# Index lookup of the chosen key pairs: coded difference and smallest absolute value in place of comparison, product and sum

**Trace summary.** One profiled execution on the slowest core, in us unless ns is written; L12 is line 12 of the kernel. 1 busy time (PEld: TensorE's weight loads), 2 busy tenths in 40 slices (PEclk: granted clock), 3 DMA queues, 4 the chain that ended last, 5 costly groups with the idle time before them and its releaser, 6 DMA issues. The chain is left out here.

```text
span 14324.7 us, 127441 instructions
## 1 busy us (share of the span) xinstructions
PE 9013.3 (63%) x33792; PEld 5752.2 (40%) x33792; DVE 8973.5 (63%) x27112; ACT 5477.8 (38%) x12847; POOL 8160.7 (57%) x8204
## 2 busy tenths in 40 slices
PE   5754456676657666676667766676666766443376
PEld 3432223453435433454334433454334444332254
DVE  2266664667756676667856676666756677666623
ACT  1123332445434443444434443344424444333321
POOL 0037774677547673677636774577736776577700
PEclk6575556555765567555765557555675557555566
DMA  0012222222122212222122222122122221222210
GB/s 17 3 41 56 60 54 62 62 66 62 43 64 68 66 49 52 62 68 63 48 57 64 64 60 59 49 68 67 50 56 59 67 64 40 70 72 67 55 37 9
DMA packets 839532, 787.77 MB, mean 55 GB/s; under 512 B 627218, under 2 KB 672115, under 8 KB 838724
## 3 DMA queue, kind: packets, MB, share of 16 engines
q0 software_dynamic: 262400, 537.92, 14.3%
q1 hardware_dynamic: 576358, 241.20, 7.1%
HBM read 688.05 MB, written 90.49 MB: 54 GB/s over the span
## 5 line engine op out<-in xcount | busy, mean ns | idle before, releaser
L1710 POOL DMA_INDIRECT rows<-in_k_table,gidx x8192 | 8153.0, 995 | 5428.9 <-issue 2423.6
L1695 ACT ACTIVATE rows<-rows,wnow 128x128 f32<-128x128 f32 x8192 | 2575.5, 389 | 1569.3 <-DMA rows<-in_k_table,gidx 1555.1
L725 PE MATMUL psum<-kT,qT 64*128 64x512 f32 (+11 forms) x2880 | 1649.4, 835 | 743.9 <-DVE part_max L827 664.7
L827 DVE CUSTOM_DVE_ANT_0 probs<-psum,strip 128x512 f32<-128x512 f32 (+5 forms) x1440 | 755.1, 543 | 1704.1 <-PE psum L725 1696.0
L738 PE MATMUL psum<-sb_c_ident,probs 128*128 128x128 f32 (+2 forms) x4320 | 1072.0, 381 | 626.6 <-ACT turned_probs L797 395.5
L797 ACT COPY turned_probs<-psum 128x512 f32<-128x512 f32 (+3 forms) x1152 | 545.3, 473 | 2066.5 <-PE psum L738 2064.8
L1828 DVE TENSOR_REDUCE kv_tile<-rows 128x128 f32<-128x1152 f32 x512 | 1080.9, 2111 | 313.3 <-ACT rows L1695 173.0
L738 PEld LDWEIGHTS psum<-sb_c_ident,probs 128*128 128x128 f32 (+2 forms) x4320 | 685.9, 208 | 1428.9 <-issue 999.0
L1831 DVE TENSOR_REDUCE rows<-rows 128x128 f32<-128x1024 f32 x512 | 969.2, 1893 | 273.0 <-ACT rows L1695 147.3
L752 PE MATMUL psum<-v_h,turned_probs 128*128 128x65 f32 x4608 | 977.2, 375 | 126.7 <-DVE y_h L857 125.5
L752 PEld LDWEIGHTS psum<-v_h,turned_probs 128*128 128x128 f32 x4608 | 961.1, 301 | 153.3 <-issue 127.4
(11 more groups left out here) (447 smaller groups left out, 14519.7 us busy)
## 6 DMA issues: line engine op xcount, KB each, us to landing
rows<-in_k_table,gidx POOLq DMA_INDIRECT x8192, 2.5
dram_kv<-kv_tile SPq DMA_DIRECT2D x64, 512.0 KB
q_h<-dram_q SPq DMA_DIRECT2D x128, 256.0 KB
k_h<-dram_kv SPq DMA_DIRECT2D x128, 256.0 KB
dram_qpk<-qpkT SPq DMA_DIRECT2D x32, 576.0 KB
qt<-dram_qpk SPq DMA_DIRECT2D x72, 256.0 KB
dram_y<-y_h SPq DMA_DIRECT2D x64, 288.0 KB
y_all<-dram_y SPq DMA_DIRECT2D x8, 2304.0 KB, 11.0
```

Of the source, the lines that this page charges most:

```text
L725: nc.tensor.matmul(psum[0:rows, r:r + b - a], qT[part, tile(t)], kT[part, a:b], start=True, stop=True).then_inc(*scored.up())
L827: nc.vector.tensor_tensor_reduce(hb.probs[p % 2][0:rows, a:b], psum[0:rows, r:r + b - a], mask, 1.0, LOWEST, ALU.add, ALU.max, accum_out=h ...
L1695: ins = nc.scalar.activation(row(n, k), row(n, k), ACT.Copy, scale=wnow[:, t % 2, h, n % 4 * 4 + k:n % 4 * 4 + k + 1])
L1710: nc.gpsimd.indirect_dma_start(out=row(n, k), out_offset=None, in_=io["k_table"], in_offset=bass.IndirectOffsetOnAxis(ap=gidx[:, t % 2, h, ...
```

**Old kernel.**

| | before |
|---|---|
| median of 3 runs | 14341.17 us |
| profiled execution, its span | 14326.5 us, 14324.7 us |
| PE / DVE / ACT / POOL busy | 9013.3 / 8973.5 / 5477.8 / 8160.7 us |
| share of the span | 63% / 63% / 38% / 57% |
| POOL, tenths in 40 slices | 0037774677547673677636774577736776577700 |

**Task.**

```python
q = (x @ Wq_pk).reshape(b, n, P, HEADS, DIM_KEY).transpose(2, 0, 1, 3, 4)
sim = jnp.einsum('pbnhd,pkhd->pbnhk', q, pk_keys)          # 2 x 8 heads x 64 keys
scores, idx = jax.lax.top_k(sim, PK_TOPK)                  # 16 of 64
index = idx[0][..., :, None] + 64 * idx[1][..., None, :]   # pairs
score = scores[0][..., :, None] + scores[1][..., None, :]
final_scores, pk_idx = jax.lax.top_k(score, FINAL_TOPK)    # 16 best pairs
final_indices = jnp.take_along_axis(index, pk_idx, axis=-1)
final_scores = jax.nn.softmax(final_scores, axis=-1)
# rows of a key and value table are then fetched by final_indices and mixed
```

**Change tried.** The position table is stored as position x 65536 in place of position. Once per tile, the chosen positions are multiplied by 65536 (in place of a plain conversion), and the coded positions are added to the pair indices (8 x 50 per partition, a new operation). Then per head the coded indices minus the coded chosen position is formed, and the smallest absolute value over the 50 pairs is the index: the pair at the chosen place leaves its index, below 32768; every other leaves more. `HALVES` isn't used.

```diff
-        "c_iota": np.broadcast_to(np.arange(NPAIR), (P, NPAIR)),
+        "c_place": np.broadcast_to(np.arange(NPAIR) * CODE, (P, NPAIR)),
...
-                    step(nc.vector.tensor_copy(flat(fposf), flat(fpos)))
+                    step(nc.vector.tensor_scalar(flat(fposf), flat(fpos), CODE, None, ALU.mult))
+                    step(nc.vector.tensor_tensor(cidx[:], cidx[:], bc(coded_place, [P, PKH, NPAIR], 1), ALU.add))
                     yield
...
                     for h in range(PKH):
-                        step(nc.vector.tensor_tensor(hot, bc(fposf[:, h, :], [P, TOPK, NPAIR], 2),
-                                                     bc(iota, [P, TOPK, NPAIR], 1), ALU.is_equal))
-                        step(nc.vector.tensor_tensor(hot, hot, bc(cidx[:, h, :], [P, TOPK, NPAIR], 1), ALU.mult))
-                        step(nc.vector.tensor_reduce(gidf[:, h, :], hot, AX.X, ALU.add))
+                        step(nc.vector.tensor_tensor(far, bc(cidx[:, h, :], [P, TOPK, NPAIR], 1),
+                                                     bc(fposf[:, h, :], [P, TOPK, NPAIR], 2), ALU.subtract))
+                        step(nc.vector.tensor_reduce(gidf[:, h, :], far, AX.X, ALU.min, apply_absolute_value=True))
                         yield
```

More of the change, by code:

```diff
@@ L38 @@
 NPAIR = _off
+CODE = 65536.0
+HALVES = 5
 def constants():
@@ L278, in build @@
         headoff = const("c_headoff", [P, PKH])
-        iota = const("c_iota", [P, NPAIR])
+        coded_place = const("c_place", [P, NPAIR])
         ownhead = const("c_ownhead", [P, 4, C])
@@ L1781, in search @@
                     step(ins)
-                    step(nc.vector.tensor_copy(flat(fposf), flat(fpos)))
+                    step(nc.vector.tensor_scalar(flat(fposf), flat(fpos), CODE, None, ALU.mult))
+                    step(nc.vector.tensor_tensor(cidx[:], cidx[:], bc(coded_place, [P, PKH, NPAIR], 1), ALU.add))
                     yield
-                    hot = sim2[:].rearrange("p g k -> p (g k)")[:, 0:TOPK * NPAIR].rearrange("p (k n) -> p k n", n=NPAIR)
+                    far = sim2[:].rearrange("p g k -> p (g k)")[:, 0:TOPK * NPAIR].rearrange("p (k n) -> p k n", n=NPAIR)
                     for h in range(PKH):
-                        step(nc.vector.tensor_tensor(hot, bc(fposf[:, h, :], [P, TOPK, NPAIR], 2),
-                                                     bc(iota, [P, TOPK, NPAIR], 1), ALU.is_equal))
-                        step(nc.vector.tensor_tensor(hot, hot, bc(cidx[:, h, :], [P, TOPK, NPAIR], 1), ALU.mult))
-                        step(nc.vector.tensor_reduce(gidf[:, h, :], hot, AX.X, ALU.add))
+                        step(nc.vector.tensor_tensor(far, bc(cidx[:, h, :], [P, TOPK, NPAIR], 1),
+                                                     bc(fposf[:, h, :], [P, TOPK, NPAIR], 2), ALU.subtract))
+                        step(nc.vector.tensor_reduce(gidf[:, h, :], far, AX.X, ALU.min, apply_absolute_value=True))
                         yield
```

**Effect.** Faster: a run takes 2.3% less time than it did.

The changed kernel took 14011.26 us, the median of 3 runs (13982.77 to 14032.2), against 14341.17 us before: a ratio of 0.9768 with a 95% interval of 0.974 to 0.9796, some 330 us or 2.3% less.

The account below looks back on a forecast made before the run. Full passes were taken as bound mostly by GpSimd's gathers, otherwise by the interleaved lanes. Savings of 60 us in first searches and 100 us where lanes set the pace made about -160 us: 14180 us, range 14040 to 14290.

Parts of the forecast that it names:

- the pace is set by GpSimd's gathers most of the time: In the full passes GpSimd's gathers bind mostly, interleaved lanes otherwise: 1555 us of ScalarE waits against 813 us of GpSimd waits.
- a fifth to a quarter of what VectorE saves outside the first search of each pass: Where the lanes set the pace, earlier sums free the ring sooner: 100 us saved.
- The first search of a pass: At each pass's start GpSimd waits on serial VectorE work: 7.4 us saved in each of 8 passes, 60 us.
- VectorE's saving: On VectorE, removing 576 products saves 572.0 us; less the new addition, about 535 us net, 67 us per batch.
- The addition over 128x400: New VectorE operation, half the product's size: about 0.5 us x 72 = 36 us, estimated from the product's 993 ns.
- The way to no gain: In 576 VectorE reductions, absolute-value minimum at half speed gives back 568 us, leaving about 14350 us; within 0.2% had chance 0.09.

**Why the prediction was right in direction and half the size.**

The changed kernel took 14011.26 us, 330 us less than the 14341.17 us before; 14180 us had been forecast, 160 us less.

**Main cause.** The saving comes from the six full passes of the pipeline, in which all three lanes (the front, search and back parts of three batches, interleaved in one program order) run. There the lanes' own work, which VectorE handles in one fixed order, sets the pace, and GpSimd waits for VectorE's sums to free its ring, the buffer of gathered rows. These passes lost 394 us of VectorE work and 319 us of time (9902 to 9583 us); GpSimd's waits for ring space in them fell from 809 to 480 us. With a second subtraction per head put in for the product in these six passes alone (424 us of VectorE) they took 9874 us again, the waits for ring space were 774 us, and the kernel took 14301.55 us, against 14329.84 us for the kernel before on that chip. With the same put in for the two passes at the ends of the pipeline alone, in which two lanes run, each got some 71 us of VectorE and lasted 9 us longer, and the kernel took 14029.12 us. What counts is the time of the work and not its signal and wait: a one-column copy as an extra step ahead of each of the 576 subtractions gave these six passes 63 us of VectorE and made them 50 us longer, and the kernel took 14024.26 us. How far the work of other engines also counts there wasn't tried.

**The step that failed: "the pace is set by GpSimd's gathers most of the time" in the full passes.** It was read from GpSimd's 1.29 us a gather and from 1555 us of ScalarE's waits for gathered rows against 813 us of GpSimd's waits for the lanes, both over the whole span. By stage the comparison turns round. In the six full passes ScalarE waited for rows 68.8 us and GpSimd for the ring 809 us; in the two passes with two lanes ScalarE waited 720 and 767 us, GpSimd for the ring some 2 us each. Gathers do bind, but chiefly in those two. So the prediction put 100 us, a fifth to a quarter of what VectorE saves outside the first search of each pass, on the path. Measured, the rest was 330 - 56 = 274 us of 525 - 56 = 469 us, or 58%.

**The first search of a pass: right.** GpSimd cannot gather before the first tile's search is done, and 7.4 us in each of eight passes, 60 us, were forecast; GpSimd's wait for it fell from 2191.0 to 2135.2 us, 56 us. It is nearly all that the two-lane passes gained: 6 and 7.5 us.

**VectorE's saving: right.** Forecast were 535 us net, measured 524.7. The addition over 128x400 took 576 ns, where half of the product's 993 ns had been taken.

**The way to no gain, a minimum at half the speed of the sum: it did not happen.** The smallest absolute value took 986 ns, as the sum did.

**Where the other 19% of the full passes went.** Of the 394 us of VectorE, 370 came off GpSimd's waits: 329 for the ring and 41.5 for the first search. Longer gathers (24 us) and idle time put down to issue (29 us) took 53 back. The other 23 or so are open. ScalarE's waits for rows in these passes rose from 69 to 377 us, a sign that gathers set the pace in more stretches; but with the extra subtraction in the two-lane passes alone they were 231 us, in the same program of six passes and the same time, so they don't measure the loss. Leaving out seven of eight subtractions, 376 us of VectorE there, gave 210 us (56%): the waits for the ring stayed at 465 us in place of 480, and the gathers took 169 us less. Why less of it counted is not shown.

**What to carry to other kernels.**

Before saying which of two producers sets the pace, cut the waits by stage and compare them within a stage; a total over the span can be made up by stages in which the question doesn't arise. In a merged in-order program an engine that is busy two thirds of the time can still be the one whose work counts: ask who waits for its results in that stage. A small change of the whole time can be the sum of two larger ones: a one-column copy added ahead of each subtraction cost the six full passes 50 us and made the two passes with two lanes 28.5 us shorter.

**What the runs showed of the hardware that was not expected.**

A gather on GpSimd takes 0.94 us when undisturbed, and is held when it begins while VectorE is in an operation with two tensor operands in SBUF. The timeline of the changed kernel around two heads (start, duration, engine, line, operation), other engines left out:

```profile
1194.66 0.94 POOL L1712 DMA_INDIRECT rows<-in_k_table,gidx  x1 [0.30 <-issue]
...
1195.40 0.98 DVE L1789 TENSOR_TENSOR sim<-cidx,fposf 128x800 f32<-128x800 f32 x1
...
1195.91 1.29 POOL L1712 DMA_INDIRECT rows<-in_k_table,gidx  x1 [0.31 <-issue]
1196.42 0.99 DVE L1791 TENSOR_REDUCE gidf<-sim 128x16 f32<-128x800 f32 x1
...
1197.44 0.99 DVE L1789 TENSOR_TENSOR sim<-cidx,fposf 128x800 f32<-128x800 f32 x1
1197.51 1.74 POOL L1712 DMA_INDIRECT rows<-in_k_table,gidx  x1 [0.30 <-issue]
...
1198.46 0.99 DVE L1791 TENSOR_REDUCE gidf<-sim 128x16 f32<-128x800 f32 x1
1199.55 0.94 POOL L1712 DMA_INDIRECT rows<-in_k_table,gidx  x1 [0.30 <-issue]
```

Both held gathers end 0.82 us after the subtraction over them ends (1197.20 after 1196.38, 1199.25 after 1198.43), however early in it they began; the gather that began before the first subtraction wasn't held. Over the whole trace, 412 of 424 gathers that began during a subtraction took over 1.0 us, against 6 of 1809 that began during a reduction, which has one tensor operand, and none of 95 that began during a product with one operand in PSUM (`drive`). The Trainium skill's page "SBUF — State Buffer", section "SBUF: two separate sides", says that VectorE and GpSimd share a pair of ports as an exclusive lock for whichever starts first, which a VectorE operation with two SBUF inputs takes against a GpSimd operation that reads SBUF. The trace agrees where VectorE starts first: the gather reads its indices from SBUF, and was held 0.35 and 0.80 us here. Where the gather starts first it shows no lock: 273 subtractions that began during a gather took 0.97 to 1.02 us, like the rest; why is open.

This had no part in the gain: the gathers' busy time went from 8153.0 to 8176.6 us with the product removed, since the subtraction that stays holds gathers about as often, 412 against 392 of the comparison and the product together. It depends on the order of VectorE's work: with a one-column copy ahead of each subtraction 297 were held, and the gathers took 8067.9 us in all. In the two passes with two lanes, where gathers set the pace, that is time: 13 and 17 us less of gathers there made them 12 and 16.5 us shorter.

The last pass (the back part of the last batch alone), whose program is the same in all kernels here, took 694.7 us before and 711.0 us after, with TensorE at a mean granted clock of 0.62 and 0.60 of full speed (a mixture of its two levels, 1.2 and 2.4 GHz) and busy 494 and 518 us. That alone took back 16 us of the gain in the profiled executions; in the six traces it took 695 to 717 us, the longer the lower the granted clock (0.62 to 0.59). What sets the clock there wasn't tried.
